# Linear attention over eight cores: q of the second tile behind kv's products, one denominator per tile, hF ahead of the second gelus

**Profiler page.** The page is one execution under the profiler, slowest core; times in us unless marked ns, Lnnn a source line. Parts: engine busy times, 40 slices in busy tenths (PEclk is TensorE's granted clock), DMA queues, the critical chain, the costliest instruction groups (busy, mean ns, idle before and its releaser), DMA issues.

```text
span 120.4 us, 2595 instructions; the slowest of 8 cores (119.2 to 120.4 us)
## 1 busy us (share of the span) xinstructions
PE 112.8 (94%) x874; PEld 106.9 (89%) x874; DVE 87.7 (73%) x299; ACT 75.1 (62%) x190; POOL 40.9 (34%) x67
## 2 busy tenths in 40 slices
PE   6997899999999999989998999999998997999970
PEld 6996899999999999979995979899897996999970
DVE  2047577444899799968858989898988896999132
ACT  4234884967757699758983857576573913873320
POOL 7052468727459360024745131130503060000011
PEclk9999999999999999999999999999999999999998
DMA  3899999984799994000000000000000000000001
GB/s 108 167 304 301 312 336 343 293 255 177 220 378 356 314 329 155 0 0 3 0 8 0 3 0 0 0 5 0 3 0 0 5 0 0 0 0 5 0 0 44
DMA packets 2895, 13.32 MB, mean 111 GB/s; under 512 B 321, under 2 KB 1089, under 8 KB 2498
## 3 DMA queue, kind: packets, MB, share of 16 engines
q1 hardware_dynamic: 2882, 13.15, 34.6%
HBM read 13.02 MB, written 0.13 MB: 109 GB/s over the span
## 4 chain that ended last, share of the span: by engine, by line
PE 83%; DVE 7%; POOL 3%; issue 2%; ACT 1%; POOLq 1%
PE bank L485 12%; PE bank L374 10%; PE bank L379 10%; PE bank L375 10%; PE bank L384 4%; PE bank L621 4%; PE bank L656 4%; PE bank L368 3%; PE bank L593 3%; PE bank L629 3%; POOL rs L362 2%; PE bank L680 2%; PE bank L710 2%; PE bank L681 1%; PE bank L581 1%
## 5 line engine op out<-in xcount | busy, mean ns | idle before, releaser
L362 POOL TENSOR_TENSOR rs<-mv,minus_half 128x1 f32<-128x1 f32 (+1 forms) x18 | 10.2, 577 | 51.2 <-DVE mv L338 51.2
L1388 POOL TENSOR_TENSOR w1lo<-expert,w1hi 128x512 fp32r<-128x512 f32 x14 | 17.9, 1294 | 12.7 <-ACT w1hi L785 12.7
L1142 DVE SCALAR_TENSOR_TENSOR p<-bank,router,g 128x256 f32<-128x256 f32 x32 | 15.3, 477 | 8.7 <-ACT g L855 6.5
L855 ACT ACTIVATE g<-bank,router 128x256 f32<-128x256 f32 x32 | 15.1, 473 | 8.5 <-PE bank L379 7.7
L374 PE MATMUL bank<-x1hi,w1hi 128*128 128x256 f32 x60 | 19.5, 325 | 0.0
L485 PE MATMUL bank<-expert,p 128*128 128x128 f32 x128 | 19.4, 275 | 0.0
L379 PE MATMUL bank<-x1lo,w1hi 128*128 128x256 f32 x64 | 17.5, 281 | 0.0
L485 PEld LDWEIGHTS bank<-expert,p 128*128 128x128 f32 x128 | 16.9, 190 | 0.4 <-ACT bank L822 0.2
L375 PE MATMUL bank<-x1hi,w1lo 128*128 128x256 f32 x60 | 16.7, 279 | 0.0
L384 PE MATMUL bank<-mean_of 128*128 128x128 f32 (+1 forms) x94 | 13.9, 291 | 1.0 <-POOL st L1368 1.0
L384 PEld LDWEIGHTS bank<-mean_of 128*128 128x128 f32 x94 | 12.9, 208 | 1.2 <-POOL st L1368 1.0
(11 more groups left out here) (219 smaller groups left out, 281.7 us busy)
## 6 DMA issues: line engine op xcount, KB each, us to landing
expert<-in_expert SPq DMA_DIRECT2D x6, 768.0 KB, 9.2
tern<-in_tern SPq DMA_DIRECT2D x1, 2816.0 KB, 19.3
att_w<-in_att_w SPq DMA_DIRECT2D x1, 1536.0 KB, 9.5
late<-in_late SPq DMA_DIRECT2D x1, 1087.5 KB, 16.4
expert<-in_expert SPq DMA_DIRECT2D x2, 512.0 KB, 7.8
expert<-in_expert SPq DMA_DIRECT2D x2, 256.0 KB, 9.3
e_b<-in_e_b SPq DMA_DIRECT2D x1, 384.0 KB, 10.8
router<-in_router SPq DMA_DIRECT2D x1, 233.0 KB, 7.0
```

Source lines behind the costliest of these rows:

```text
L362: nc.gpsimd.tensor_tensor(rs[:, t:t + n], mv[:, 1, t:t + n], minus_half[:, 0:n], ALU.pow).then_inc(steps.sem, 1)
L855: nc.scalar.activation(g[:, s % 2, :], gate_bank[s % 2][:, 0:N], ACT.Gelu_apprx_tanh, bias=router[:, at:at + 1]).then_inc(moe_gelu, 1)
L1142: nc.vector.scalar_tensor_tensor(out=p[:, e % 2, j, :], in0=up_bank[s % 2][:, 0:N], scalar=router[:, at:at + 1], in1=g[:, s % 2, :], op0=A ...
L1388: nc.gpsimd.tensor_tensor(w1lo[:, e % W1SETS, half], expert[:, e % SLOTS, EXPERT["w1"]][:, half], w1hi[:, e % W1SETS, half].bitcast(F32), ...
```

**Starting point.**

| | us |
|---|---|
| time, median of 3 (122.16 to 122.22) | 122.16 |
| time of the profiled execution | 122.31 |
| its span on the slowest core | 120.4 |
| TensorE busy | 112.8 (94%) |
| VectorE busy | 87.7 (73%) |
| ScalarE busy | 75.1 (62%) |
| GpSimd busy | 40.9 (34%) |

**Computes.**

```python
def linear_attention(x, Wq, bq, Wk, bk, Wv, bv, g, bb):
    b, n, c = x.shape
    hd = c // NH                      # 16 heads of 8
    q = gelu(x @ Wq + bq) + 0.21
    k = gelu(x @ Wk + bk) + 0.21
    v = x @ Wv + bv
    q_r = rope(q)
    k_r = rope(k)
    to_h = lambda t: t.reshape(b, n, NH, hd).transpose(0, 2, 1, 3)
    q, k, v, q_r, k_r = map(to_h, (q, k, v, q_r, k_r))
    kmean = jnp.mean(k, axis=2, keepdims=True)
    z = 1.0 / (jnp.einsum('bhnd,bhmd->bhnm', q, kmean) + 1e-06)
    kv = jnp.einsum('bhnd,bhne->bhde', k_r, v) / n
    out = jnp.einsum('bhnd,bhde->bhne', q_r, kv) * z
    out = out.transpose(0, 2, 1, 3).reshape(b, n, c)
    return layernorm(out + x, g, bb)
for i in range(4):
    h = linear_attention(h, Wq[i], bq[i], Wk[i], bk[i], Wv[i], bv[i], lnA_g[i], lnA_b[i])
```

**Patch.** TensorE issues q of the second tile after the three products of kv instead of ahead of them. The denominators become two groups, each with its own constant product and its own bank: the first comes ahead of the outputs of tile 0, the second between the two tiles' outputs. VectorE takes one reciprocal for each tile, the first ahead of the turning of the second q, the second between `sum0` and `oz1`. ScalarE makes `hF` between the gelus of the two tiles. After the outputs TensorE waits for `z1` in every layer, since the second denominators share the bank of kv with what follows.

```diff
@@ -111,6 +111,12 @@
 def norm_steps(before=(), ends=("apply",), order=abreast):
 
     return [(f"{n}{t}", 1) for n, t in order((*before, "stats", "aggr"))] + [(f"{n}{t}", 1) for t in range(T) for n in ends]
+
+
+def ahead_of(name, new, steps):
+
+    at = steps.index((name, 1))
+    return [*steps[:at], (new, 1), *steps[at:]]
 
 
 def handed_pe(i):
@@ -297,13 +303,14 @@
         conv_vec = Steps(sem("conv_vec"), ("tap1", TAPS), ("q_bias", 1), ("tap2", len(VEC2)), ("both", 1),
                          *norm_steps(before=("sum",), ends=("apply", "k"), order=staggered))
         conv_pool = Steps(sem("conv_pool"), ("tap1", TAPS - 1), ("tap2", len(pool2) - 1), ("rstd", T))
-        att_pe = [Steps(sem(f"att_pe{i}"), ("q0", 1), ("kmean", 1), ("q1", 1), ("kvm", 1), ("den", 1), ("o0", 1), ("h_t0", 1), ("o1", 1),
-                        ("h_t1", 1), *handed_pe(i + 1)) for i in range(L)]
-        att_act = [Steps(sem(f"att_act{i}"), ("q0", 1), ("qsw0", 1), ("q1", 1), ("qsw1", 1), ("hF", 1),
+        att_pe = [Steps(sem(f"att_pe{i}"), ("q0", 1), ("kmean", 1), ("kvm", 1), ("q1", 1), ("den0", 1), ("o0", 1), ("h_t0", 1), ("den1", 1),
+                        ("o1", 1), ("h_t1", 1), *handed_pe(i + 1)) for i in range(L)]
+        att_act = [Steps(sem(f"att_act{i}"), ("q0", 1), ("qsw0", 1), ("hF", 1), ("q1", 1), ("qsw1", 1),
                          *handed_act(i + 1)) for i in range(L)]
         att_vec = [Steps(sem(f"att_vec{i}"), ("turned0", 2), ("v0", 1), ("v1", 1), ("turned1", 2), ("kmh", 1), ("kmh_eps", 1),
-                         ("q0", 2), ("kvm", 1), ("q1", 2), ("z", 1), *norm_steps(before=("oz", "sum"), order=staggered,
-                                                           ends=("apply", "k") if i + 1 < L else ("apply",))) for i in range(L)]
+                         ("q0", 2), ("kvm", 1), ("z0", 1), ("q1", 2),
+                         *ahead_of("oz1", "z1", norm_steps(before=("oz", "sum"), order=staggered,
+                                                           ends=("apply", "k") if i + 1 < L else ("apply",)))) for i in range(L)]
         att_pool = [Steps(sem(f"att_pool{i}"), ("kr0", 1), ("rstd", T)) for i in range(L)]
         ffn_pe = Steps(sem("ffn_pe"), ("up", T * FC), ("down", T), ("T", T))
         ffn_act = Steps(sem("ffn_act"), ("gelu", T * FC))
@@ -398,7 +405,7 @@
         conv_bank, c2_bank, vec_bank, x2_vec_bank = [bank[5], bank[0]], bank[6:8], bank[1], bank[7][:, 0:N + 2 * PAD]
         kv_bank, q_bank, small_bank, kvm_bank = bank[0:2], [bank[2], bank[7]], bank[5], bank[6]
         o_bank, h_bank = q_bank, turn_bank
-        kmean, den = small_bank[:, 0:1], small_bank[:, 32:32 + T * HEADS]
+        kmean, den = small_bank[:, 0:1], [small_bank[:, 32:32 + HEADS], kvm_bank[:, 2 * D:2 * D + HEADS]]
         up1_bank, down_bank = [bank[i] for i in (0, 1, 2, 7, 4, 3)], bank[5:7]
         tgate_bank, tup_bank = [bank[i] for i in (0, 1, 5, 3)], [bank[i] for i in (2, 7, 6, 4)]
         h1_bank, h2_bank, ty_bank = [bank[i] for i in (0, 2, 1, 7)], [bank[i] for i in (5, 6, 3, 4)], [bank[0], bank[2]]
@@ -646,15 +653,24 @@
                 m, act, vec, pool = att_pe[i], att_act[i], att_vec[i], att_pool[i]
                 was_act = att_act[i - 1] if i else conv_act
                 pe.wait_ge(q_scaled, i + 1)
-                for t in range(T):
-                    pe.wait_ge(was_act.sem, was_act.after(f"k{t}"))
-                    mm = nc.tensor.matmul(kmean, kg[:, t, :], mean_of[:, 0:1], start=(t == 0), stop=(t == T - 1))
-                    if t == T - 1:
-                        mm.then_inc(m.sem, 1)
+                def query(t):
+
                     pe.wait_ge(was_act.sem, was_act.after(f"nF{t}"))
                     for n in range(2):
                         mm = nc.tensor.matmul(q_bank[t][:, tile(n)], q_w[:, i, tile(n)], nF[:, tile(t)], start=True, stop=True)
                     mm.then_inc(m.sem, 1)
+
+                def denominator(t):
+
+                    nc.tensor.matmul(den[t], c21[:], kmh_eps[:], start=True, stop=False)
+                    pe.wait_ge(act.sem, act.after(f"q{t}"))
+                    nc.tensor.matmul(den[t], qg[:, tile(t)], kmh[:], start=False, stop=True).then_inc(m.sem, 1)
+
+                pe.wait_ge(was_act.sem, was_act.after("k0"))
+                nc.tensor.matmul(kmean, kg[:, 0, :], mean_of[:, 0:1], start=True, stop=False)
+                query(0)
+                pe.wait_ge(was_act.sem, was_act.after("k1"))
+                nc.tensor.matmul(kmean, kg[:, 1, :], mean_of[:, 0:1], start=False, stop=True).then_inc(m.sem, 1)
 
                 pe.wait_ge(pool.sem, pool.after("kr0"))
                 pe.wait_ge(vec.sem, vec.after("v0"))
@@ -664,18 +680,15 @@
                 nc.tensor.matmul(kvm_bank[:, 0:D], kc[:, 1, :], kv_p[:, 1, D:2 * D], start=False, stop=False)
                 pe.wait_ge(vec.sem, vec.after("turned1", 1))
                 nc.tensor.matmul(kvm_bank[:, 0:D], ks[:, 1, :], kv_p[:, 1, D:2 * D], start=False, stop=True).then_inc(m.sem, 1)
+                query(1)
 
                 pe.wait_ge(set_pool.sem, set_pool.after("c21"))
                 pe.wait_ge(vec.sem, vec.after("kmh_eps"))
-                nc.tensor.matmul(den.rearrange("p (t h) -> p t h", t=T), c21[:], kmh_eps[:].unsqueeze(1).to_broadcast([P, T, HEADS]),
-                                 start=True, stop=False)
-                for t in range(T):
-                    pe.wait_ge(act.sem, act.after(f"q{t}"))
-                    mm = nc.tensor.matmul(den[:, t * HEADS:(t + 1) * HEADS], qg[:, tile(t)], kmh[:], start=False, stop=(t == T - 1))
-                mm.then_inc(m.sem, 1)
-
+                denominator(0)
                 pe.wait_ge(vec.sem, vec.after("kvm"))
                 for t in range(T):
+                    if t == 1:
+                        denominator(1)
                     pe.wait_ge(vec.sem, vec.after(f"q{t}", 1))
                     nc.tensor.matmul(o_bank[t][:, 0:D], qc[:, tile(t)], kvm[:], start=True, stop=False)
                     nc.tensor.matmul(o_bank[t][:, 0:D], qs[:, tile(t)], kvm[:], start=False, stop=True).then_inc(m.sem, 1)
@@ -683,6 +696,7 @@
                     pe.wait_ge(act.sem, act.after("hF"))
                     nc.tensor.transpose(h_bank[t][:, tile(t)], hF[:, tile(t)], ident).then_inc(m.sem, 1)
 
+                pe.wait_ge(vec.sem, vec.after("z1"))
                 if i + 2 < L:
                     kv_weights(i + 2)
                     early_kv(i + 1, m, act, vec, lambda: kv_biases(i + 2))
@@ -692,7 +706,6 @@
                 else:
                     stay_warm(kvm_bank, 6)
 
-                    pe.wait_ge(vec.sem, vec.after("z"))
                     pe.wait_ge(tern_hi, 1)
                     for t in range(T):
                         mm = nc.tensor.matmul(down_bank[t][:, 0:D], blank[:, 0:P], blank[:, 0:D], start=True, stop=True)
@@ -933,14 +946,17 @@
             for i in range(L):
                 m, pe = att_act[i], att_pe[i]
                 was_act = att_act[i - 1] if i else conv_act
-                for t in range(T):
+                def query_gelus(t):
+
                     act.wait_ge(pe.sem, pe.after(f"q{t}"))
                     for n, dst in enumerate((qg, qsg)):
                         nc.scalar.activation(dst[:, tile(t)], q_bank[t][:, tile(n)], ACT.Gelu,
                                              bias=q_bias[:, n * L + i:n * L + i + 1]).then_inc(m.sem, 1)
 
+                query_gelus(0)
                 act.wait_ge(was_act.sem, was_act.after(f"nF{T - 1}"))
                 nc.scalar.activation(hF[:], nF[:], ACT.Identity, scale=col("gain", i), bias=col("shift", i)).then_inc(m.sem, 1)
+                query_gelus(1)
                 split_tern(i + 1)
                 handed(i + 1, m, pe, att_vec[i])
 
@@ -1257,14 +1273,20 @@
 
                 dve.wait_ge(pe.sem, pe.after("kvm"))
                 nc.vector.tensor_tensor(kvm[:], kvm_bank[:, 0:D], late[:, LATE["headmask"]], ALU.mult).then_inc(m.sem, 1)
+                def inverted(t):
+
+                    dve.wait_ge(pe.sem, pe.after(f"den{t}"))
+                    nc.vector.reciprocal(z[:, t * HEADS:(t + 1) * HEADS], den[t]).then_inc(m.sem, 1)
+
+                inverted(0)
                 turned_q(1, 0)
                 turned_q(1, 1)
-                dve.wait_ge(pe.sem, pe.after("den"))
-                nc.vector.reciprocal(z[:], den).then_inc(m.sem, 1)
 
                 def divided(t):
 
-                    dve.wait_ge(m.sem, m.after("z"))
+                    if t == 1:
+                        inverted(1)
+                    dve.wait_ge(m.sem, m.after(f"z{t}"))
                     dve.wait_ge(pe.sem, pe.after(f"o{t}"))
                     nc.vector.tensor_tensor(sums[t].rearrange("p (h e) -> p h e", e=HD), o_bank[t][:, 0:D].rearrange("p (h e) -> p h e", e=HD),
                                             z[:, t * HEADS:(t + 1) * HEADS].unsqueeze(2).to_broadcast([P, HEADS, HD]),
```

**Estimate beforehand.** In the attention layers nearly gapless TensorE and VectorE close behind were taken as two tied chains. Each came to about +0.1 us a layer, +0.4 us over four layers: 122.55 us, range 121.8 to 122.95.

**After the run.** Change in run time: +1.6%.

| | before | after |
|---|---|---|
| time, median of 4 | 122.19 us | 124.19 us |
| time of the profiled execution | 122.31 us | 124.36 us |
| its span on the slowest core | 120.4 us | 122.5 us |
| from xhat of tile 0 ahead of the first layer to the same instruction of the last layer | 26.61 us | 28.56 us |

The ratio is 1.0155, with a 95% interval of 1.014 to 1.017: slower by 1.9 us (0.0155 of 122.19; the medians stand 2.0 apart), where 0.4 us was forecast, and outside the range. The last line of the table is read from VectorE's timeline (starts at 64.86 and 91.47 us before, 64.97 and 93.53 after, on the slowest core of each). It is the sharpest measure here: in each kernel the eight cores agree on it within 0.05 us, while the times of a kernel carry an interval of 0.1 to 0.3% of their ratio.

The account below looks back on a forecast made before the run.

Parts of the forecast that it names:

- +0.1 us a layer on TensorE's list: Attention layers, up to the last turned h: 0.2 us added for the doubled constant product, 0.1 us of mask waiting removed.
- Its term for the second constant product: Denominators on TensorE: issuing their constant product twice, at 0.11 us each half plus a further weight load, adds 0.2 us.
- The term set against it: First output product on TensorE: its 0.10 us wait for masked kv (0.32 instead of 0.22) goes.
- VectorE's chain: Outputs, division, sum, statistics, power, xhat, transpose: tied with TensorE's list, and about 0.1 us a layer longer.
- the second division lose 0.3 us: VectorE's oz1: the second reciprocal between sum0 and oz1 adds 0.32 us to their 0.23, delaying oz1 by 0.3 us.
- The 0.15 us that the first division should gain: VectorE's first division: denominators ready 0.2 us sooner, but z0 and both turnings of the second q ahead; 0.15 us gained.
- the 0.3 that was foretold: VectorE's mask of kv: q behind kv allows it about 0.5 us sooner, held to about 0.3 by VectorE's turning of q.
- The move of hF: ScalarE, between the two tiles' gelus: costs nothing either way, as ScalarE is busy for about 70% of a layer.
- The strongest way to the other side: oz0 and sum0, 0.15 us or more sooner, carry the layer: -0.15 us a layer, 121.55 us; faster overall had chance 0.29.

**Why the prediction was wrong.**

The main cause: TensorE's list became longer by 0.49 us in an attention layer, through waits that the moved work had covered and a product that was doubled, and the second tile's outputs, which carry the layer, come 0.39 us later. Taken away one after another, the parts gave this, measured as the time from VectorE's normalised tile 0 ahead of the first layer to the same instruction of the last layer (26.61 us before, 28.56 after, every core within 0.05):

| taken away, each on top of the one above | us given back over four layers |
|---|---|
| TensorE's wait for the second reciprocal | 0.27 |
| the second constant product | 0.55 |
| kv's wait for GpSimd's sum alone | 0.02, within the spread of the cores |
| kv's wait for VectorE's turned k of tile 1, which stood right behind it | 0.77 |
| left | 0.34 |

The last kernel of that ladder took 122.69 us, 1.0023 times the kernel before. What is left fits a wait of 0.10 us a layer ahead of the second tile's outputs, for the second q, whose gelu and turning come later in the new order; that is read from timelines, and no run took it away. The rows depend on their order: a wait taken away alone can leave another in its place.

The three parts of the change weigh unequally. Moving `hF` alone in the kernel before left the stretch at 26.61 us. With q of the second tile put back ahead of kv and all else as changed it was 28.59 us, so the denominators in two groups cost the whole 1.98 us by themselves. Moving q as well (28.56 us) gained nothing: it took away a wait for the mask of kv, 0.21 us a layer, which the split had made, and brought one for kv's inputs, 0.19. The move of q alone, in the kernel before, was not run.

Point by point:

- **The direction was right, the size was not.** The prediction had +0.1 us a layer on TensorE's list. Its term for the second constant product, 0.2 us, was right in the trace (one pair of weight loads, 0.22); left out, it gave 0.14 us a layer back, as 0.09 of waiting for the second q then showed. The term set against it, and two that it did not have, are the miss.
- **A wait that was none.** The prediction took 0.10 us off, as TensorE's wait for the masked kv that would go. It had read it from the first output product, which shows 0.32 us in the chain of waits and the next 0.22. In the changed kernel the mask is done at 75.83 us, the outputs' first load is at 76.12, and the product still shows 0.32, in both tiles. The weight loads of the kernel before already keep their pace of 0.22 a pair there: the mask is done at 75.43 us, and the outputs' first load follows at 75.50, two pairs behind the load at 75.05. Nothing was to be had.
- **The cover of kv's inputs was not priced.** The prediction let q go behind kv at no cost. This is the largest row. In the old order q of the second tile, 0.45 us of loads, gave GpSimd and VectorE the time to finish the turned k. Moved behind kv, it leaves TensorE waiting 0.19 us in the layer shown (0.27 in the first). When only the wait for GpSimd's sum was taken away, 0.02 us came back, since VectorE's k of tile 1 was as late; when that was taken away too, 0.77 us did.
- **The new wait behind the outputs was not priced.** The diff lets TensorE wait for the second reciprocal ahead of the next layer's work, as both use one bank. Loads show 0.10 us there; with the denominators in another bank 0.27 us came back, 0.09 in each of the first three layers; in the fourth the wait holds up nothing that is measured here.
- **VectorE's chain was too short and wrong in cause.** The prediction let the second division lose 0.3 us because a reciprocal was put ahead of it, and the first gain 0.15. That leaves 0.15 us a layer for the statistics behind the second one (the prediction rounded it to 0.1, or 0.4 us in all instead of 0.6). The division came 0.39 us later, but because its outputs did: with the reciprocal left out, the time stayed (28.28 against 28.29 us) and VectorE sat idle for 0.39 us in its place. The 0.15 us that the first division should gain were 0.06: the mask was 0.28 us sooner (75.54 against 75.14, in a layer that starts 0.68 later), about the 0.3 that was foretold, but the outputs stood behind q and denominators in TensorE's list, and their last load was only 0.05 us sooner (76.35 against 75.72).
- **The move of hF is free**, as foretold: alone in the kernel before it gave 122.33 us, ratio 0.9999.
- **The strongest way to the other side** was that the first division and sum, come sooner, carry the layer, because the second reciprocal hides in a wait of the second division for its outputs. It does hide there, as leaving it out changed nothing, but the outputs that it hides behind are late, and the first division does not carry the layer: the statistics of tile 0 stand behind the second division in VectorE's list.

The traces also show why the old order was good. It had two latencies to cover: k's turning, with q of tile 1 (0.45 us), and kv's mask, with the denominators of both tiles (0.67 us). The new order covers the mask with q and leaves k's turning bare, and puts 0.44 us of denominators between the tiles' outputs, where no wait had stood in the old order. Putting q back does not help (124.25 us): then one tile's denominators, 0.44 us, are all that covers the mask, and its wait shows 0.21 us.

**What to carry to other kernels.**

Independent work that stands between a producer and its consumer is cover: before moving it, look at the wait that it hides at its old place, and take all inputs of the next instruction, not only the latest, as a second may be just as late (here the wait for GpSimd hid one for VectorE). Read gaps of a saturated TensorE from the pace of its weight loads, which is steady, and not from the lengths of modelled matmuls. A narrow product costs TensorE's list as many loads as a wide one (here 0.22 us for 16 columns as for 128), so one that serves both tiles doubles in price when it is issued for each.

**What the runs showed of the hardware.**

A float32 product with 1, 16 or 32 moving columns took TensorE 0.22 us of its list (two loads 0.11 apart), as one with 128 did, at a granted clock of 1.00. The chain of waits gave the first narrow one behind wide ones 0.12 to 0.14 us, a further narrow one behind it 0.22, and the first wide product after them 0.32 instead of 0.22, though the loads kept their pace. So the cheapness of the one and the length of the other belong together, and neither is a saving or a wait.
